# A graph-attention layer: where the identity, W and x come from and which engine copies what in the first 300 microseconds

### What is the reference?

```python
# x (6144, 512) f32, adj (6144, 6144) int32, W (8, 512, 64), a1 and a2 (8, 64)
h  = einsum('ni,hif->hnf', x, W)
s1 = einsum('hnf,hf->hn', h, a1)
s2 = einsum('hnf,hf->hn', h, a2)
scores = leaky_relu(s1[:, :, None] + s2[:, None, :], slope 0.2)
att = softmax(where(adj[None] > 0, scores, -9e15), axis=-1)
out = elu(transpose(einsum('hnm,hmf->hnf', att, h), (1, 0, 2)).reshape(6144, 512))
return layernorm(x + out)          # over the last axis, no scale or shift
```

### Which lines change?

- The identity `id32` is made by DVE (a column of numbers by doubling, its transpose, and an `is_equal`), not by POOL; POOL keeps the other constants.
- W, a1 and a2 are loaded through ACT's DMA queue, not SP's.
- Eight x tiles can be in flight (XR = 8), not four; `make_wa` comes on DVE after six norms, not ahead of all tiles; the square of W is taken by ACT.
- ACT alone copies x tiles out of PSUM. Scores of group i are multiplied at tile 4i+13, not 4i+5.
- Early adjacency units come every fourth tile from tile 14 on, not every sixth from tile 5.
- h tiles use PSUM banks 2 to 5, not 0 to 3; the last turning of scores comes after the first h tile; the first segment of the heads waits for the h tiles bank by bank, from bank 2 on.
- Of the eight compares of each of the first three segments, ACT makes two and DVE six; before it was six and two.

```diff
+MADE_ACT = (0, 1)
+MADE_DVE = ((2, 3), (4, 5), (6, 7))
+XR = 8
...
-            return t // 6 if t % 6 == 5 and t // 6 < EARLY else None
+            return (t - 14) // 4 if t >= 14 and t % 4 == 2 and (t - 14) // 4 < EARLY else None
...
-                if t >= 4:
-                    sp.wait_ge(x_turned, t - 3)
-                    sp.wait_ge(x_normed, t - 3)
-                sp.dma_start(xs[:, t % 4], x_r[t]).then_inc(x_loaded[t % 4], 16)
+                if t >= XR:
+                    sp.wait_ge(x_turned, t - XR + 1)
+                    sp.wait_ge(x_normed, t - XR + 1)
+                sp.dma_start(xs[:, t % XR], x_r[t]).then_inc(x_loaded[t % XR], 16)
...
+            for t in range(NT):
                 load_x(t)
-                k = early_unit(t - 2)
+                if t in (10, 13):
+                    load_unit((t - 10) // 3)
+                k = early_unit(t - XR - 1)
...
+            for s, a in enumerate((a1, a2)):
+                act.dma_start(av[:, s], a.rearrange("h f -> (h f)").partition_broadcast(P)).then_inc(w_loaded, 16)
+            for c in range(KC):
+                act.dma_start(Wsb[:, c].rearrange("p (h f) -> p h f", h=NH),
+                              W[:, c * P:(c + 1) * P, :].rearrange("h p f -> p h f")).then_inc(w_loaded, 16)
             for t in range(NT):
-                if t % 2:
-                    act.wait_ge(x_turned, t + 1)
-                    act.copy(xT[:, t].rearrange("p c j -> p (c j)"), ps[:, 1]).then_inc(xt_act, 1)
-                if t % 4 == 3 and t >= 7:
-                    copy_scores(t // 4 - 1)
+                if t % 4 == 2 and t >= 14:
+                    copy_scores((t - 14) // 4)
+                act.wait_ge(x_turned, t + 1)
+                act.copy(xT[:, t].rearrange("p c j -> p (c j)"), ps[:, 2 + t % 2]).then_inc(xt_act, 1)
...
+            dve.memset(ones[:, 0:1], 0.0).then_inc(column_made, 1)
+            for k in range(7):
+                dve.wait_ge(column_made, k + 1)
+                dve.tensor_scalar(ones[:, 1 << k:2 << k], ones[:, 0:1 << k], float(1 << k), None, ALU.add
+                                  ).then_inc(column_made, 1)
+            dve.wait_ge(column_made, 8)
+            for k in range(0, P, 32):
+                dve.transpose(at_row[k:k + 32, :], ones[k:k + 32, k:k + 32]).then_inc(row_made, 1)
+            dve.wait_ge(row_made, 4)
+            dve.tensor_scalar(id32[:, :], ones[:, :], at_row[:, 0:1], None, ALU.is_equal).then_inc(ident_made, 1)
...
             for t in range(NT):
-                if t % 2 == 0:
-                    dve.wait_ge(x_turned, t + 1)
-                    dve.tensor_copy(xT[:, t].rearrange("p c j -> p (c j)"), ps[:, 0]).then_inc(xt_dve, 1)
+                if t == 6:
+                    make_wa()
...
                 turn_x(t)
-                if t >= 5 and t % 4 == 1:
-                    scores(t // 4 - 1)
-                if t >= 9 and t % 4 == 1:
-                    turn_scores(t // 4 - 2)
+                if t >= 13 and t % 4 == 1:
+                    scores(t // 4 - 3)
+                if t >= 17 and t % 4 == 1:
+                    turn_scores(t // 4 - 4)
...
-            turn_scores(NT // 4 - 2)
-            turn_scores(NT // 4 - 1)
+            for i in range(NT // 4 - 3, NT // 4):
+                scores(i)
+                turn_scores(i - 1)
...
-            pe.wait_ge(xt_dve, NT // 2)
             for t in range(NT):
                 h_tile(t)
+                if t == 0:
+                    turn_scores(NT // 4 - 1)
...
-            pe.wait_ge(h_free, NT)
             pe.sem_inc(evac_a, 1)
             pe.sem_inc(evac_b, 1)
...
+                            if n == 0 and s == 0 and bank >= 2:
+                                pe.wait_ge(h_free, NT - 5 + bank)
```

More of the change, by code:

```diff
@@ L110, in zf @@
             return z[:, at:at + 4 * n].bitcast(F32)
-        xs = zf(0, 4 * K).rearrange("p (a f) -> p a f", a=4)
+        xs = zf(0, XR * K).rearrange("p (a f) -> p a f", a=XR)
         PAIR_B = 2 * NH * 2 * REG * 2
@@ L132, in vh @@
             return vhs[0 if t % 2 == 0 else 1 if t < MOVED else 2]
-        junk = vhs[0][:, 0]
+        junk = adjt[:, 20480:20480 + K * 4].bitcast(F32)
         bd = zf(12416, 2 * NH * NT).rearrange("p (s h t) -> p s h t", s=2, h=NH)
@@ L158, in bass_gat @@
         mpack = sb("mpack", [P, P // 4], BF16)
+        at_row = sb("at_row", [P, 32], F32)
         r32 = sb("r32", [P, P // 4], F32)
@@ L188, in bass_gat @@
         pool_made = sem("pool_made")
+        column_made = sem("column_made")
+        row_made = sem("row_made")
         ident_made = sem("ident_made")
@@ L193, in bass_gat @@
         wn_step = sem("wn_step")
-        x_loaded = [sem(f"x_loaded{k}") for k in range(4)]
+        x_loaded = [sem(f"x_loaded{k}") for k in range(XR)]
         x_turned = sem("x_turned")
         x_normed = sem("x_normed")
-        xt_dve = sem("xt_dve")
         xt_act = sem("xt_act")
@@ L494, in _ @@
                     evac_unit(k)
-            copy_scores(NT // 4 - 1)
+                if t == 9:
+                    act.wait_ge(w_loaded, 16 * (KC + 2))
+                    act.activation(wsq, Wsb, ACT.Square).then_inc(wsq_done, 1)
+            for i in range(NT // 4 - 3, NT // 4):
+                copy_scores(i)
             act.wait_ge(tab_dve, 1)
@@ L505, in h_tile @@
             def h_tile(t):
-                bank = ps[:, t % 4].rearrange("p (h f) -> p h f", h=NH)
+                bank = ps[:, 2 + t % 4].rearrange("p (h f) -> p h f", h=NH)
                 vhf = [vh(t)[:, g].rearrange("p (h f) -> p h f", h=NH) for g in range(2)]
@@ L522, in h_tile @@
                 act.activation(stage(t)[:, :, 0, 0:D], vhf[0], ACT.Copy, scale=1.0 / LO).then_inc(hi_made, 1)
-            FIRST = 30
+            FIRST = (30, 34, 39)
             for t in range(NT):
@@ L533, in _ @@
                     evac_unit(k)
[L534 to L541, removed]
+                for q in range(MADE):
+                    c = t - FIRST[q]
+                    if 0 <= c < len(MADE_ACT):
+                        if c == 0:
+                            act.wait_ge(s1b_loaded[0], 16)
+                            act.wait_ge(h_ready, (O_CMP + (q + 1) * RB) // (K * 4) + 1)
+                        i = compare(0, q, MADE_ACT[c])
+                        if c == len(MADE_ACT) - 1:
+                            i.then_inc(cmp_act, 1)
             def low_parts(n, half):
@@ L623, in _, with make_wa @@
         def _(dve):
[L624 to L634, removed]
+            dve.memset(ones[:, 0:1], 0.0).then_inc(column_made, 1)
[8 more added lines that the diff above has]
+            dve.tensor_scalar(id32[:, :], ones[:, :], at_row[:, 0:1], None, ALU.is_equal).then_inc(ident_made, 1)
+            dve.wait_ge(ident_made, 1)
+            dve.memset(ones[:, :], 1.0).then_inc(column_made, 1)
+            def make_wa():
+                dve.wait_ge(w_loaded, 16 * (KC + 2))
+                dve.scalar_tensor_tensor(wprod[:, 0], Wsb, -1.0, av[:, 0:1, :].to_broadcast([P, KC, NH * D]),
+                                         ALU.mult, ALU.mult).then_inc(wa_step, 1)
+                dve.tensor_tensor(wprod[:, 1], Wsb, av[:, 1:2, :].to_broadcast([P, KC, NH * D]),
+                                  ALU.mult).then_inc(wa_step, 1)
+                for s in range(2):
+                    dve.wait_ge(wa_step, s + 1)
+                    dve.tensor_reduce(Wa[:, :, s * NH:(s + 1) * NH],
+                                      wprod[:, s].rearrange("p c (h f) -> p c h f", h=NH), AX.X, ALU.add
+                                      ).then_inc(wa_step, 1)
             def cast_unit(g):
@@ L645, in read_scores @@
                 dve.tensor_copy(sc[:, :, i * (NT // 2):(i + 1) * (NT // 2)],
-                                ps[:, 2 + i, 0:NT // 2 * 2 * NH].rearrange("p (t h) -> p h t", h=2 * NH)
+                                ps[:, i, 0:NT // 2 * 2 * NH].rearrange("p (t h) -> p h t", h=2 * NH)
                                 ).then_inc(sc_ready, 1)
-            cast_unit(0)
             for t in range(NT):
-                if t % 2 == 0:
-                    dve.wait_ge(x_turned, t + 1)
-                    dve.tensor_copy(xT[:, t].rearrange("p c j -> p (c j)"), ps[:, 0]).then_inc(xt_dve, 1)
-                dve.wait_ge(x_loaded[t % 4], (t // 4 + 1) * 16)
+                if t == 6:
+                    make_wa()
+                dve.wait_ge(x_loaded[t % XR], (t // XR + 1) * 16)
                 if t:
                     dve.wait_ge(x_normed, t)
-                dve.tensor_tensor_reduce(junk, xs[:, t % 4], xs[:, t % 4], 1.0, 0.0, ALU.mult, ALU.add,
+                dve.tensor_tensor_reduce(junk, xs[:, t % XR], xs[:, t % XR], 1.0, 0.0, ALU.mult, ALU.add,
                                          xn[:, t:t + 1]).then_inc(x_normed, 1)
+                if t == 11:
+                    cast_unit(0)
                 k = early_unit(t)
@@ L661, in _ @@
                     cast_unit(k + 1)
-                if t == NT // 2 + 12:
```

(90 more changed lines are left out.)

### What did one profiled run look like?

The page is one execution under the profiler, slowest core; times in us unless marked ns, Lnnn a source line. Parts: engine busy times, 40 slices in busy tenths (PEclk is TensorE's granted clock), DMA queues, the critical chain, the costliest instruction groups (busy, mean ns, idle before and its releaser), DMA issues. The chain is left out here.

```text
span 2531.2 us, 87246 instructions
## 1 busy us (share of the span) xinstructions
PE 2425.5 (96%) x39896; PEld 2279.5 (90%) x39896; DVE 2298.7 (91%) x2225; ACT 2175.5 (86%) x2611; POOL 2.9 (0%) x18
## 2 busy tenths in 40 slices
PE   5899899999999999999999999999999999999996
PEld 2444499999999999999999989999999999999996
DVE  5676789999999999999999999999999999999997
ACT  1288899999988999988999889999889999899995
POOL 0000000000000000000000000000000000000000
PEclk9999899999999999999999999999999999999998
DMA  6678764544755546755546565456564455332210
GB/s 190 206 224 267 245 245 144 196 172 165 282 185 188 184 144 217 246 193 188 174 160 233 204 230 183 144 186 234 190 232 168 162 199 194 135 133 80 101 61 35
DMA packets 261058, 463.16 MB, mean 183 GB/s; under 512 B 14664, under 2 KB 186696, under 8 KB 242248
## 3 DMA queue, kind: packets, MB, share of 16 engines
q1 hardware_dynamic: 260688, 457.55, 52.8%
HBM read 387.71 MB, written 69.80 MB: 181 GB/s over the span
## 5 line engine op out<-in xcount | busy, mean ns | idle before, releaser
L1095 PE MATMUL ps<-shared 128*128 128x130 f16 x36864 | 2136.1, 220 | 49.0 <-DVE z L788 27.2
L1095 PEld LDWEIGHTS ps<-shared 128*128 128x128 fp8e4 x36864 | 2111.5, 98 | 56.7 <-issue 56.7
L477 ACT ACTIVATE shared<-z,n 128x1024 int8<-128x1024 f32 x864 | 915.3, 1137 | 12.6 <-PE ps L1095 10.5
L477 ACT ACTIVATE shared<-s1b,n 128x1024 int8<-128x1024 f32 x864 | 916.4, 1138 | 6.7 <-PE ps L1095 6.6
L744 DVE TENSOR_TENSOR shared<-shared,adjt 128x2048 int32<-128x2048 int32 x288 | 658.4, 2286 | 106.5 <-ACT shared L477 106.0
L752 DVE TENSOR_TENSOR shared<-shared,adjt 128x2048 int32<-128x2048 int32 x288 | 657.6, 2283 | 0.0
L732 DVE TENSOR_SCALAR shared<-s1b,sc 128x1024 int8<-128x1024 f32 x288 | 202.8, 746 | 4.5 <-PE ps L1095 4.5
L732 DVE TENSOR_SCALAR shared<-z,sc 128x1024 int8<-128x1024 f32 x288 | 202.8, 746 | 0.0
L640 DVE TENSOR_SCALAR adj_f<-adj_in 128x2048 uint8<-128x2048 int32 x144 | 175.6, 1220 | 14.5 <-PE ps L1004 13.9
L1068 PE MATMUL ps<-shared 128*128 128x512 f32 x384 | 168.8, 596 | 0.0
L473 ACT CAST z<-ps 128x512 int32<-128x512 f32 x120 | 69.3, 577 | 109.9 <-PE ps L1004 109.9
(11 more groups left out here) (104 smaller groups left out, 637.2 us busy)
## 6 DMA issues: line engine op xcount, KB each, us to landing
shared<-v_scratch SPq DMA_DIRECT2D x144, 1040.0 KB, 8.5
adj_in<-in_adj_dram SPq DMA_DIRECT2D x144, 1024.0 KB, 6.8
adjt_scratch<-z SPq DMA_DIRECT2D x120, 256.0 KB, 6.9
adjt<-adjt_scratch SPq DMA_DIRECT2D x30, 1024.0 KB, 9.0
v_scratch<-z SPq DMA_DIRECT2D x12, 1040.0 KB, 6.2
z<-in_x_dram SPq DMA_DIRECT2D x48, 256.0 KB, 2.8
s1b<-negs_scratch SPq DMA_DIRECT2D x24, 512.0 KB, 6.5
z<-negs_scratch SPq DMA_DIRECT2D x24, 512.0 KB, 6.7
```

The lines of the kernel that those rows point to most:

```text
L477: return act.activation(cmp_i8[s % 3][:, c * IB:(c + 1) * IB], s1b[n % 2], ACT.Sign, bias=n2[:, h, s * SEG + c:s * SEG + c + 1])
L1095: return pe.matmul(ps[:, r // PER_BANK, at:at + REG], m[:, c * IB + t * P:c * IB + (t + 1) * P], V[hp][:, s * SEG + c, sg], start=first, s ...
```

### What were the times without the change?

| | before |
|---|---|
| median of 3 runs | 2535.68 us (2534.48 to 2536.32) |
| profiled execution, its own time | 2533.09 us |
| span of the profile | 2531.2 us |
| PE busy | 2425.5 us (96%) |
| PEld busy | 2279.5 us (90%) |
| DVE busy | 2298.7 us (91%) |
| ACT busy | 2175.5 us (86%) |
| PE busy from 10 to 30 us | 3.91 us |
| PE busy from 40 to 120 us | 71.50 us |
| PE busy from 120 to 280 us | 160.00 us |
| PE busy from 280 to 320 us | 29.88 us |
| DMA, mean over the span | 183 GB/s |

### Did it help?

| | before | changed |
|---|---|---|
| median | 2535.08 us (2534.33 to 2536.32, 4 runs) | 2509.35 us (2508.54 to 2512.22, 4 runs) |
| ratio | | 0.99, 95% interval 0.9883 to 0.9917 |
| profiled execution, its own time | 2533.09 us | 2509.89 us |
| span of the profile | 2531.2 us | 2508.1 us |
| PE busy | 2425.5 us (96%) | 2423.8 us (97%) |

What follows compares the result with a forecast made beforehand. PE was taken to bound the whole kernel but for two stretches, the start and the end of h. The terms 14 - 1.5 + 8.9 + 2.7 - 2 gave 22 us less, so 2513 us, range 2504 to 2522.

Steps and rivals of the forecast that it cites:

- the earlier start of h: From the kernel's start to the first h tile: h starts about 14 us earlier, near 106 us.
- the longer h stage: H stage: about 1.5 us longer, with the last scores turned behind the first h tile and the tables later.
- the first scores at 24 us: Kernel start: first scores at 24 us instead of 31.94, 8 us earlier; W must still land and Wa takes nine.
- 1.5 us of vanished waits: Between first scores and first h tile: some of PE's waits for DVE's copies go, some 1.5 us.
- The 4.4 us for eight tiles turned ahead: Behind the first scores: eight x tiles fewer remain to be turned, 4.4 us at 1.09 for two.
- the 8.92 us that PE waited at the end of h: End of the h stage: ACT has 12 compares less, so PE's 8.92 us wait for it goes.
- The rival: End of h, compares as before: bank-by-bank waiting suffices, heads start at 279, lose under 1.5 us; no chance given.
- The first segment: First segment of the heads: its slow pace, 10.04 us where following ones take 7.3, goes, gaining 2.7 us.
- the wait for the next unit's cast: After the first segment: PE finds the next adjacency unit not yet cast, costing about 2 us.
- The lead: Heads behind the first segments: they stay bound by PE, so the time gained before is kept.
- The way in which the change was thought to lose: First stage and heads: W some 15 us late, first heads DVE-bound, 2542 us; slower by over 0.2% had chance 0.03.

### Why was the prediction right?

The prediction was 2513 us, in a range of 2504 to 2522; the kernel took 2509.35. Its mechanisms held, and two terms were too small: the earlier start of h, put at 14 us, was 17.5, and the longer h stage, put at 1.5, was 2.3.

- The main cause is that x tiles no longer wait for W and Wa (W contracted with a1 and a2). It brings PE's first h tile from 120.28 to 102.78 us, 17.5 of the 23.1 us between the spans; the prediction gave it 14. With four x tiles in flight instead of eight, the rest as changed but for adjacency loads four tiles earlier, the first h tile came at 121.56 and the kernel stayed only 9.6 us under the one before: nothing of the gain was left. With the scores multiplied one group late again it came at 108.33, so 5.6 of the 17.5 us went. The late scores let PE go on turning, and the ring holds the tiles to be turned. A third part was not undone by itself: ACT now makes all copies of x tiles, and before the change PE's longest wait here, 13.31 us, was for DVE's copy of a tile while DVE made Wa. What this part alone is worth is not shown.
- Inside this term the prediction had two errors that nearly cancel, so that 14 came as near as it did is partly luck. It put the first scores at 24 us, 8 earlier; with nine for Wa this leaves W at about 15. They came at 27.08, only 4.9 earlier, because W landed at 18.05 instead of 13.79, beside eleven x loads. Against this it counted only 1.5 us of vanished waits; PE's idle time between the first scores and h fell by 5.4 us, as every wait for an x tile went. It did not count that the first scores would take 3.59 instead of 5.49 us; this pace may be chance, since with all h tiles awaited before the heads, the first stage as changed, they took 5.53. The 4.4 us for eight tiles turned ahead is borne out: with the scores one group late PE was busy 5.85 us longer on the way to h, 1.6 of it in the first scores, which took 5.18 us there; that leaves 4.3.
- The second cause is ACT. It was to lose 12 compares and with them the 8.92 us that PE waited at the end of h. PE then waited for nothing there. With the compares shared as before, in the changed kernel, h stage and first three segments took 7.6 us more. The rival, that waiting for h bank by bank did it, fell: with the heads waiting for all h tiles again these stretches took 0.7 us more, less than the 2.2 us by which kernels that have these stretches as changed differ among themselves.
- The h stage was to lose 1.5 us by the tables coming later and the last scores being turned in it. From PE's first h tile to the unit behind the last one it took 2.3 us more (173.64 before, 175.97 now); 1.15 of it is the wait for the first weighed tile, the rest small waits for adjacency units and the turning of the last scores.
- The first segment was to gain 2.7 us and the wait for the next unit's cast to cost 2. They measured 2.55 (10.04 to 7.49) and 2.52. What the prediction had no term for comes behind: after that wait the next two segments took 15.88 instead of 14.67 us, so the first three segments together became 1.39 us longer. This does not always come: with the identity made by POOL again, and with the scores one group late, the wait was as long and the two segments took 14.67, at a granted clock of 1.00 instead of 0.94.
- The lead was to be kept, since the heads are bound by PE. All that follows took 2202.37 us against 2202.61.
- The way in which the change was thought to lose, W late by 15 us and heads bound by DVE, did not come: W was 4.3 us late, and DVE's 12 more compares fitted into the h stage.

Two parts that head the description of the change bring little. With POOL making the identity again, which then came at 14.79 us, the first h tile came 2.7 us later, and 2.2 is what the first stage scatters. With W through SP's queue again it came at 102.85, no change. The Trainium skill (DMA: Bandwidth & Descriptors, Issuing engines are not separate DMA queues) says that transfers started by different engines run on the same 16 DMA engines and interleave, so that a second issuing engine saves issue time alone. The traces agree: W through ACT's queue only traded its place with the x tiles. In the changed kernel DVE started on the third x tile at 9.32 us and on W at 18.05; with W through SP's queue it started on the third x tile at 13.94 and on W at 17.09, where W was already there.

### What carries over to other kernels?

Where a stage needs a late operand for only part of its work, let the rest run ahead of it, and give the ring the depth for that: with late scores but a ring of four, nothing of the gain was left here. Before an engine that ends a stage last is made faster, see what else it does there; moving 12 compares to an engine with room was worth 7.6 us, a finer wait nothing that could be told from chance. And cut a span at events that both traces have: the stage that comes out equal tells whether a lead is kept.

### What was not expected of the hardware?

Issuing can hold a computing engine. The four loads of W took ACT's queue 10.01 us to issue, beside SP's x loads, and 4.12 us on SP's queue in the kernel before; ACT's first work came behind them, and its first copy of an x tile at 12.98 us; with W on SP's queue that came at 4.80. The rows are from the timeline of the changed kernel:

```profile
1.65 10.01 ACTq L486 DMA_DIRECT2D shared<-in_L_gnn_W_dram  x4
...
11.69 1.28 ACT L492 ACT_TABLE_LOAD   x1 [11.69 <-issue]
12.98 1.07 ACT L492 COPY shared<-ps 128x512 f32<-128x512 f32 x2
```

Transposes alone brought PE to its faster pace. These are PE's weight loads for transposes in the changed kernel, eight or four a row:

```profile
13.68 1.57 PEld L1033 LDWEIGHTS ps<-id,z 128*128 128x128 f32 x8 [5.01 <-issue]
...
17.39 1.57 PEld L1033 LDWEIGHTS ps<-id,z 128*128 128x128 f32 x8 [0.29 <-issue]
...
19.24 0.42 PEld L1033 LDWEIGHTS ps<-id,z 128*128 128x128 f32 x4 [0.28 <-issue]
```

Eight take 1.57 us, and from 19.24 on four take 0.42, with nothing but transposes since 13.68. The view by stretch gives the granted clock as 1.00 all through this, so in this start the pace of the rows tells more than that figure. Later the figure and the pace go together: with the scores one group late the granted clock was 0.65 from 17 to 27.16 us, while PE waited 9.98 us, and the scores behind it took 5.18 us where the next took 3.61. The Trainium skill (TensorE: Matmul & The Clock Gate, What's actually happening) has PE at two rates, 1.2 and 2.4 GHz, by how busy it has been; these rows agree with the slower one behind a wait, though only a part of the 5.18 us can have run at it. The wait alone does not settle it: behind 2.22 us of waiting for Wa the same scores took 3.59 us in the changed kernel, and behind 2.24 us they took 5.53 in the run with all h tiles awaited.
